# Second attention: inverse norm of rows from the variance, one power for two roots, and a new order of work on four engines

**Profiler page.** One profiled execution on the slowest core, in us unless ns is written; L12 is line 12 of the kernel. 1 busy time (PEld: TensorE's weight loads), 2 busy tenths in 40 slices (PEclk: granted clock), 3 DMA queues, 4 the chain that ended last, 5 costly groups with the idle time before them and its releaser, 6 DMA issues.

```text
span 1013.4 us, 22071 instructions
## 1 busy us (share of the span) xinstructions
PE 819.8 (81%) x6408; PEld 602.9 (59%) x6408; DVE 654.0 (65%) x1969; ACT 596.0 (59%) x1816; POOL 529.8 (52%) x614
## 2 busy tenths in 40 slices
PE   3699999999989746863453478999989999998874
PEld 2467777777769746762442135666666666666563
DVE  5277777777776754443552357788868888887553
ACT  2187787887860004651432157888868888877640
POOL 4164444444442862327541476777757777776311
PEclk9999999999999857995667589999999999999895
DMA  6544434334310452321100000000010000000000
GB/s 155 173 151 150 154 140 156 147 147 157 140 48 1 128 159 73 100 79 40 26 18 11 0 1 2 2 1 2 1 41 0 10 21 0 1 1 2 12 11 21
DMA packets 62302, 62.91 MB, mean 62 GB/s; under 512 B 13995, under 2 KB 50334, under 8 KB 62110
## 3 DMA queue, kind: packets, MB, share of 16 engines
q1 hardware_dynamic: 60190, 57.95, 17.2%
q0 software_dynamic: 2048, 4.20, 1.5%
HBM read 17.55 MB, written 23.00 MB: 40 GB/s over the span
## 4 chain that ended last, share of the span: by engine, by line
PE 59%; DVE 10%; issue 8%; POOL 8%; ACT 7%; SPq 3%; DVEq 2%; DMA 2%; POOLq 1%; ACTq 0%
PE psum L1397 6%; PE psum L1134 6%; PE psum L1157 5%; PE psum L1178 5%; PE psum L1167 5%; PE psum L1147 4%; PE psum L1455 4%; PE psum L1517 4%; PE psum L1411 3%; ACT scratch L1036 3%; POOL big L734 3%; PE psum L1477 3%; PE psum L1302 3%; PE psum L1311 2%; POOL routed_in L691 2%
## 5 line engine op out<-in xcount | busy, mean ns | idle before, releaser
L644 POOL TENSOR_TENSOR scratch<-scratch 128x256 f32<-128x256 f32 (+1 forms) x128 | 105.7, 826 | 151.8 <-DVE scratch L1625 147.2
L1036 ACT ACTIVATE scratch<-psum,scratch 128x128 f32<-128x128 f32 x256 | 113.8, 458 | 48.1 <-DVE scratch L1957 46.3
L883 ACT ACTIVATE scratch<-psum,scratch 128x256 f32<-128x256 f32 x256 | 117.7, 472 | 8.2 <-DVE scratch L1643 8.0
L785 POOL TENSOR_TENSOR big<-big 128x512 f32<-128x512 f32 x64 | 81.2, 1269 | 77.0 <-DVE big L1938 77.0
L794 POOL TENSOR_TENSOR scratch<-scratch,mhalf 128x16 f32<-128x16 f32 x32 | 93.0, 2905 | 18.1 <-DVE scratch L1944 18.1
L1397 PE MATMUL psum<-wqkv,scratch 128*128 128x512 f32 x128 | 72.8, 652 | 20.0 <-DVE big L1938 15.0
L1929 DVE TENSOR_REDUCE scratch<-big 128x8 f32<-128x512 f32 x64 | 43.7, 683 | 60.5 <-ACT big L1010 60.3
L1134 PE MATMUL psum<-scratch 128*128 128x256 f32 x256 | 67.9, 389 | 8.8 <-DMA scratch<-xT 7.7
L873 ACT ACTIVATE scratch<-psum,scratch 128x256 f32<-128x256 f32 x64 | 30.3, 473 | 64.4 <-PE psum L1134 64.2
L1010 ACT ACTIVATE big<-psum 128x512 f32<-128x512 f32 x64 | 38.5, 601 | 46.1 <-PE psum L1397 46.1
L1157 PE MATMUL psum<-scratch 64*128 64x128 f32 (+1 forms) x512 | 60.0, 353 | 1.1 <-ACT scratch L883 1.1
(11 more groups left out here) (270 smaller groups left out, 2245.2 us busy)
## 6 DMA issues: line engine op xcount, KB each, us to landing
routed_in<-zfill SPq DMA_DIRECT2D x64, 256.0 KB, 2.2
scratch<-w_qkv SPq DMA_DIRECT2D x64, 193.0 KB, 2.2
scratch<-xT SPq DMA_DIRECT2D x64, 128.0 KB, 2.1
scratch<-routed_in SPq DMA_DIRECT2D x47, 64.0 KB, 1.8
routed_out<-scratch SPq DMA_DIRECT2D x47, 64.0 KB, 1.7
big<-in_L_ffn_W SPq DMA_DIRECT2D x1, 2048.0 KB
wqkv<-in_L_ffn_wqkv SPq DMA_DIRECT2D x2, 512.0 KB
big<-in_L_ffn_b SPq DMA_DIRECT2D x1, 1024.0 KB
```

Source lines behind the costliest of these rows:

```text
L644: pool.tensor_tensor(y, y, rs[s][:, t, :].unsqueeze(2).to_broadcast([P, 2, n]), ALU.mult).then_inc(b_p, 1)
L785: pool.tensor_tensor(qk[s][t][:, j * INNER:(j + 1) * INNER], t1[i % 2], t2[i % 2], ALU.add).then_inc(f_add, 1)
L883: last = act.activation(pr[s][:, t, h, :], scores_of(s)[:, h, t * S:(t + 1) * S], ACT.Exp, bias=nb[s][:, 2 * t + h:2 * t + h + 1], accum_o ...
L1036: last = act.activation(p1[k][:, h, t, :], bank(h)[:, t * P:(t + 1) * P], ACT.Exp, bias=nb1[k][:, h, t:t + 1], scale=rq8[s][:, t, 2 * a + ...
```

**Old kernel.**

| what | us |
|---|---|
| median of 3 runs (1015.46 to 1017.61) | 1016.18 |
| the profiled execution | 1015.2 |
| its span, first to last instruction | 1013.4 |
| PE busy in the span | 819.8 (81%) |
| DVE busy | 654.0 (65%) |
| ACT busy | 596.0 (59%) |
| POOL busy | 529.8 (52%) |

**Reference program.**

```python
def _L1_attn_ref(data, W1, b1, W2):            # data: (8, 256, 128)
    sq = jnp.sum(data * data, axis=-1, keepdims=True)
    normed = data * jax.lax.rsqrt(jnp.maximum(sq, 1e-12))
    sim = jnp.einsum('bnd,bmd->bnm', normed, normed)
    counter = jnp.sum(jax.nn.relu(sim), axis=-1, keepdims=True)
    counter = jax.nn.softplus(counter @ W1 + b1)
    return jnp.concatenate([data, counter], axis=-1) @ W2
```

**Patch.** The inverse length of a row is no longer taken from the sum of squares of x2, but from the variance of the row before its normalisation. `norm_stats` writes four columns to `ve`: variance + EPS for both tiles, and max(128 x variance, TINY) for both. One power on POOL gives both roots. `normed` takes the smaller of 1e6 x the first and the second (this stands for the floor of 1e-12), applies the first to give x2, and subtracts the mean and multiplies by the second to give nrm, straight from the combined rows. `squares`, `square_floor`, `inverse_norm0` and their buffers and semaphores are gone. x2 has eight buffers for four. b runs from -2 to 12, and the order of steps in `batch` is another on all four engines: on POOL the gathers of batch b+2 stand right behind the power of batch b, and the end's power works four batches behind.

```diff
 NEG = -1e30
+TINY = 1e-30
 ABSENT = -3.0e38
...
-        x2 = [from_big(TB, D) for _ in range(4)]
-        sqj = two(from_big, TB, D)
-        ssq = two(from_big, TB)
-        mq = two(from_big, TB)
+        x2 = [from_big(TB, D) for _ in range(B)]
         rn = two(from_big, TB)
...
         sp = two(from_big, S)
-        (e_var, e_rstd, e_x2, e_ssq, e_mq, e_rn, e_nrm, e_xnps, e_xn, e_sim, e_rel, e_ctr, e_log, e_sp,
+        (e_var, e_rstd, e_nrm, e_xnps, e_xn, e_sim, e_rel, e_ctr, e_log, e_sp,
          e_o, e_y, e_yvar, e_yrstd, e_x3) = (sem(f"e_{n}") for n in (
-             "var", "rstd", "x2", "ssq", "mq", "rn", "nrm", "xnps", "xn", "sim", "rel", "ctr", "log",
+             "var", "rstd", "nrm", "xnps", "xn", "sim", "rel", "ctr", "log",
              "sp", "o", "y", "yvar", "yrstd", "x3"))
...
-            for b in range(-3, B):
+            for b in range(-2, B + 5):
                 batch(b)
...
-            gather(0)
-            gather(1)
-
             def norm_rstd(b):
                 pool.wait_ge(e_var, b + 1)
-                pool.tensor_tensor(rstd[:, b % 2, 0:TB], ve[:, b % 2, 0:TB], mhalf[:, 0:TB], ALU.pow).then_inc(e_rstd, 1)
-
-            def inverse_norm0(b):
-                pool.wait_ge(e_mq, b + 1)
-                pool.tensor_tensor(rn[b % 2][:], mq[b % 2][:], mhalf[:, 0:TB], ALU.pow).then_inc(e_rn, 1)
+                pool.tensor_tensor(rstd[:, b % 2, :], ve[:, b % 2, :], mhalf[:, 0:2 * TB], ALU.pow).then_inc(e_rstd, 1)
...
             def batch(b):
-                if batch_live(b + 3): norm_rstd(b + 3)
-                if batch_live(b): end_rstd(b)
-                if batch_live(b + 3): inverse_norm0(b + 3)
-                if batch_live(b + 5): gather(b + 5)
+                if batch_live(b): norm_rstd(b)
+                if batch_live(b + 2): gather(b + 2)
+                if batch_live(b - 4): end_rstd(b - 4)
...
-            def squares(b):
-                act.wait_ge(e_x2, b + 1)
-                for t in range(TB):
-                    last = act.activation(sqj[b % 2][:, t, :], x2[b % 4][:, t, :], ACT.Square,
-                                          accum_out=ssq[b % 2][:, t:t + 1])
-                last.then_inc(e_ssq, 1)
-
             def turned_out0(b):
...
             def batch(b):
+                if batch_live(b + 1): turned_out0(b + 1)
+                if batch_live(b): counter_out(b)
                 if batch_live(b + 1): positive(b + 1)
-                if batch_live(b + 2): turned_out0(b + 2)
-                if batch_live(b + 3): squares(b + 3)
-                if batch_live(b + 1): counter_out(b + 1)
...
                 for t in range(TB):
-                    pe.transpose(bank(b % 2)[:, t * P:(t + 1) * P], x2[b % 4][:, t, :], ident[:])
+                    pe.transpose(bank(b % 2)[:, t * P:(t + 1) * P], x2[b][:, t, :], ident[:])
                     mm = pe.transpose(bank(b % 2)[:, S + t * P:S + (t + 1) * P], nrm[b % 2][:, t, :], ident[:])
...
             def batch(b):
-                if batch_live(b + 1): similarities(b + 1)
-                if batch_live(b + 2): turn0(b + 2)
-                if batch_live(b): out0(b)
-                if batch_live(b + 1): counter(b + 1)
+                if batch_live(b - 1): counter(b - 1)
+                if batch_live(b): similarities(b)
+                if batch_live(b - 2): out0(b - 2)
+                if batch_live(b + 1): turn0(b + 1)
...
             def norm_stats(b):
-                ln_stats(lambda t: acc[:, b * TB + t, :], TB, b % 2, e_var)
+
+                k = b % 2
+                for t in range(TB):
+                    dve.bn_stats(st[:, k, t, :], acc[:, b * TB + t, :])
+                dve.drain()
+                for t in range(TB):
+                    dve.bn_aggr(mv[:, k, t, :], st[:, k, t, :])
+                dve.drain()
+                dve.tensor_scalar(ve[:, k, TB:2 * TB], mv[:, k, 0:TB, 1], float(D), TINY, ALU.mult, ALU.max)
+                dve.tensor_scalar(ve[:, k, 0:TB], mv[:, k, 0:TB, 1], EPS, None, ALU.add).then_inc(e_var, 1)
             def normed(b):
+
+                k = b % 2
                 dve.wait_ge(e_rstd, b + 1)
-                ln_apply(lambda t: x2[b % 4][:, t, :], lambda t: acc[:, b * TB + t, :], TB, b % 2).then_inc(e_x2, 1)
-
-            def square_floor(b):
-                dve.wait_ge(e_ssq, b + 1)
-                dve.tensor_scalar(mq[b % 2][:], ssq[b % 2][:], 1e-12, None, ALU.max).then_inc(e_mq, 1)
-
-            def unit_rows(b):
-                dve.wait_ge(e_rn, b + 1)
+                dve.scalar_tensor_tensor(rn[k][:], rstd[:, k, 0:TB], 1e6, rstd[:, k, TB:2 * TB], ALU.mult, ALU.min)
+                ln_apply(lambda t: x2[b][:, t, :], lambda t: acc[:, b * TB + t, :], TB, k)
+                dve.drain()
                 if b >= 2:
...
                 for t in range(TB):
-                    last = dve.tensor_scalar(nrm[b % 2][:, t, :], x2[b % 4][:, t, :], rn[b % 2][:, t:t + 1], None, ALU.mult)
+                    last = dve.tensor_scalar(nrm[k][:, t, :], acc[:, b * TB + t, :], mv[:, k, t, 0:1], rn[k][:, t:t + 1],
+                                             ALU.subtract, ALU.mult)
                 last.then_inc(e_nrm, 1)
...
             def end_stats(b):
-                y = x2[b % 4]
+                y = x2[b]
                 dve.wait_ge(e_o, b + 1)
...
                 dve.wait_ge(e_yrstd, b + 1)
-                ln_apply(lambda t: x3[:, b * TB + t, :], lambda t: x2[b % 4][:, t, :], TB, 2 + b % 2).then_inc(e_x3, 1)
+                ln_apply(lambda t: x3[:, b * TB + t, :], lambda t: x2[b][:, t, :], TB, 2 + b % 2).then_inc(e_x3, 1)
             def batch(b):
-                if batch_live(b): softplus(b)
-                if batch_live(b + 3): combine(b + 3)
-                if batch_live(b + 3): norm_stats(b + 3)
-                if batch_live(b + 3): normed(b + 3)
-                if batch_live(b): end_stats(b)
-                if batch_live(b): end_apply(b)
-                if batch_live(b + 3): square_floor(b + 3)
-                if batch_live(b + 3): unit_rows(b + 3)
+                if batch_live(b): combine(b)
+                if batch_live(b): norm_stats(b)
+                if batch_live(b - 4): end_stats(b - 4)
+                if batch_live(b): normed(b)
+                if batch_live(b - 5): end_apply(b - 5)
+                if batch_live(b - 2): softplus(b - 2)
```

**Estimate beforehand.** The second attention was taken as bound by POOL's order, gathers queued behind powers whose inputs are late. Profiled 1015.2 - 24.7 + 1.2 + 1.0 = 992.7, with the median 1.0 above it: 993.7 us, range 987 to 1002.

**Outcome.** The kernel now needs 2.6% less time.

The changed kernel takes 990.28 us in the median of 4 runs, against 1016.89 for the kernel before beside it: 0.9738 of it (95% interval 0.9721 to 0.9755), 26.6 us less. The forecast was 993.7 us, in a range of 987 to 1002. The profiled execution took 990.84 us, its span is 989.1; before it was 1013.4.

The account below looks back on a forecast made before the run.

Parts of the forecast that it names:

- POOL's step, 6.01 us: Second attention, POOL per batch: four-column power 1.04, 0.16 to the gathers, four gathers 4.81 us.
- DVE keeps up: Steps with gathers: VectorE's work of 5.46 us fits POOL's 6.01, or 5.98 against 6.75 with an end's application.
- Steps 6 and 7: Steps without gathers, set by DVE: power of batch 7 starts at 508.17 for 527.85 before, 19.7 us gained.
- The tail: From batch 7's power to the last power's end at 523.7: 15.5 us for 20.6 before, 5.0 more gained.
- What was taken back: Losses set against the gain: 1.2 us for gathers beside DVE, 1.0 for TensorE's clock in the tail.
- The drain: POOL's drain behind the last power, 5.42 us in which everyone waits, kept at its price.
- B: Rival: TensorE at its lower clock takes over, one step 6.03 us; 996 us, chance 0.15.
- The five times that stand ahead of the rivals: Trainium skill's shared-port rule: gathers beside VectorE five times as long; the forecast went by a row showing a tenth longer.
- C: Rival: DVE's single-tensor 128x128 operations stop gathers for their length, 8.1 us for the 1.2 taken; 1000.6 us, chance 0.10.
- D: Rival: several DVE operations in a row hold each gather, from 1.03 us more per gather; some 1030 us, chance 0.04.
- F: Rival: an unseen wait on POOL, an end's power behind a late product, eats the gain; 1015 us, chance 0.03.
- E: Rival: POOL's drain at the stage's end shrinks by 4.9 us; 989 us, chance 0.05.

Follow-up runs that it names:

- one line moved alone: Kernel before with POOL's gathers of b+5 moved ahead of the end's power and the inverse norm's power: 1021.60 us, 1.0079 of the kernel before.
- the whole order: The old algebra (squares, floor, second power kept) in an order like the changed kernel's, though not the same: 990.56 us, 0.9778 of the kernel before.

**Why the prediction was right, step by step.**

- *What bounds the stage, and what takes its place.* Right: POOL's gathers stood behind powers that waited. Orders with the old algebra and the new algebra in the old order part the two causes, and six more powers on POOL cost 4.0 us.
- *POOL's step, 6.01 us.* Right: measured 6.09 (464.35 to 470.44); the power of batch 6 comes 37.96 us after that of batch 0, for 37.54 worked out before anything was taken back.
- *DVE keeps up.* Right: it stood idle for 0.55 us and more in each step with gathers. The sum for the steps of batches 4 and 5 left out the end's statistics, 1.59 us on DVE, partly beside the power; the spare time covered them (0.55 and 1.21 us of idle left in batches 4 and 5). The minimum was priced at 0.15 and took 0.16 by its own record.
- *Steps 6 and 7.* Batch 7's power 43.70 us after batch 0's, for 43.52.
- *The tail.* 14.8 us from that power to the end of the last one, for 15.5. The turn was mis-sized: its 0.95 came from a row at the lower clock; at the higher one, which the sum was meant for, it took 0.49 (510.77 to 511.26).
- *What was taken back*, 2.2 us, is the term that failed. Gathers beside DVE were at 0.94 to 1.07, and the steps came out 0.4 us over their sum, not 1.2: part of the 1.02 of the earlier trace rows isn't DVE's, since the first gather in a row took 1.00 with DVE idle too (454.53), and the 4.81 for four already held one at 1.04. And the tail ran at the higher clock, so that the 1.0 for the clock wasn't there; the last power ended at 522.83, ahead of the 524 to 526 named as a sign. Without this term the profiled time would have been put at 990.5; it was 990.84, and that closeness is partly luck, as the next term shows. The median, put 1.0 us above the profiled run, came out 0.6 below it.
- *Past the stage* the profile loses 1.3 us: from the first memset of the next phase to the end it took 459.55 us before and 460.84 after, with the same code. In its first 41 us the granted clock was 0.63 before and 0.57 after, and the 56 products kept TensorE busy for 20.92 and 22.72 us (columns as in the earlier trace rows, before, then after):

```profile
553.85:595.00 41.15, 20.92 (x56) 7.62 (x56) 16.25 (x37) 10.34 (x24) 20.86 (x20) 0.63 0.02 7
528.26:569.40 41.14, 22.72 (x56) 8.29 (x56) 15.10 (x35) 8.98 (x18) 19.45 (x20) 0.57 0.02 7
```

That the clock is the reason is read from these rows; no run changed it alone. Nor is it shown to come from the change: over the twelve profiled runs this part took 457.1 to 464.4 us. The loss hides about half of what the stage did better than the forecast (25.3 us for 22.5).

- *The drain* was rightly kept at its price, but for a reason that was no reason (that a power of two columns stands right before it in both orders). That it falls to the first drain came out only by moving it.
- *The rivals.* B: TensorE had gaps of 1 to 3.4 us in every batch; it never took over. The five times that stand ahead of the rivals were no price for C: an operation of 0.3 us that held a gather for its whole length would add 0.3 at most, which is how C counts. C and D: the longest of 32 gathers took 1.067 us, for 1.057 before. F: the end's power never waited ahead of a gather; its first wait is at 509.54, after all of them. E: the drain at the phase's end kept its 5.4 us behind the last power.

**What to carry to other kernels.**

In a queue in order, ask of each instruction what stands ahead of it that it doesn't need: here DMAs that needed nothing were issued behind powers that waited for another engine. Moving them up helps only together with what consumes the step that becomes later; one line moved alone cost 8 us of stage here, the whole order brought 21.4. And where a long wait has no work in it, move the thing itself: a drain of 5.4 us was hidden by issuing it once, early, where POOL had nothing to do that others waited for.

**What the runs showed of the hardware.**

- The first drain on POOL after indirect DMAs took 5.4 us beyond the work ahead of it, in every kernel here, and the next drain then took no more than about 1.1 with the power ahead of it.
- An indirect DMA of 128 rows of 512 bytes holds POOL for 0.94 to 1.07 us, and 0.30 of issue, in nearly all cases, whatever DVE does beside it; the first in a row takes 1.00 with DVE idle. Four, in one run, took 1.30 to 1.49 at the start of an operation that reads two tensors, which I had not expected; others with the same timing took 0.94, and the reason is open.
- The power on POOL costs 0.70 us for two columns and 1.04 for four.
